# The barrier at the end of cross-attention, met without GpSimd's drain, in a Mamba-2, cross-attention and mixture-of-experts layer

### Which function is being tuned?

```python
x = x + mamba2(layernorm(x))                     # 8 heads of 64, state 128, in-projection 256 -> 1288
x = x + cross_attention(layernorm(x), ctx)       # 16 heads of 16, 361 keys, mask
xf = layernorm(x).reshape(3200, 256)             # the experts' step
topk_scores, topk_idx = jax.lax.top_k(xf @ Wg, 2)
topk_probs = jax.nn.softmax(topk_scores, axis=-1)
combine = zeros((n, 8)).at[arange(n)[:, None], topk_idx].set(topk_probs)
h = silu(einsum('nc,ech->enh', xf, W1))          # 8 experts, 256 -> 512 -> 256
y = einsum('ne,enc->nc', combine, einsum('enh,ehc->enc', h, W2))
x = x + y.reshape(x.shape)
```

### What does the change do?

The block of cross-attention is opened with `no_gpsimd_drain=True`. At its end the engines still meet at a barrier, but GpSimd no longer drains its DMA queue ahead of it. No instruction in any engine's program is changed, and the blocks of the Mamba-2 step and of the experts keep their drains.

```diff
-        block = ctx.enter_context(nc.Block())
+        block = ctx.enter_context(nc.Block(no_gpsimd_drain=True))
```

### What did one profiled run look like?

How to read it: one execution, slowest core, us unless ns; L and a number is a source line. 1 busy time by engine, 2 the same in 40 slices (tenths; PEclk the granted TensorE clock), 3 DMA queues, 4 the chain that set the end, 5 groups by cost and what they waited for, 6 DMA issues and landing times. The chain is left out here.

```text
span 1275.2 us, 28066 instructions
## 1 busy us (share of the span) xinstructions
PE 1158.0 (91%) x9931; PEld 944.1 (74%) x9931; DVE 831.7 (65%) x2718; ACT 598.6 (47%) x1234; POOL 407.6 (32%) x352
## 2 busy tenths in 40 slices
PE   4899999999958999999999999999999547999992
PEld 2566667766646888888888888888887436999992
DVE  5788888888636667768677777767767322444441
ACT  2666666666422545545545544544544212444440
POOL 1134444343441112213313323222322422444441
PEclk9899999999977999999999999999999768999996
DMA  4899980000037887787777797786784379444444
GB/s 136 184 198 199 195 175 1 1 1 1 1 89 169 199 190 173 190 225 185 204 196 186 201 238 186 200 210 168 207 214 126 129 282 307 76 77 80 79 60 124
DMA packets 171533, 193.20 MB, mean 152 GB/s; under 512 B 56569, under 2 KB 158918, under 8 KB 171334
## 3 DMA queue, kind: packets, MB, share of 16 engines
q1 hardware_dynamic: 150886, 169.78, 53.3%
q0 software_dynamic: 12304, 14.10, 6.8%
q10 hardware_dynamic: 8208, 7.53, 2.2%
HBM read 126.94 MB, written 94.37 MB: 174 GB/s over the span
## 5 line engine op out<-in xcount | busy, mean ns | idle before, releaser
L1374 DVE CUSTOM_DVE_ANT_0 scored<-psum_c,bias_row 100x362 f32<-100x362 f32 x512 | 263.2, 533 | 89.4 <-PE psum_c L1031 79.6
L1220 ACT ACTIVATE probs<-psum_c 121x800 f32<-121x800 f32 (+1 forms) x192 | 160.9, 838 | 75.0 <-PE psum_c L1056 74.9
L1031 PE MATMUL psum_c<-keys,queries 96*100 96x362 f32 x512 | 177.0, 375 | 8.2 <-DMA queries<-query_turn 6.8
L1052 PE MATMUL psum_c<-queries,keys 96*121 96x256 f32 (+1 forms) x768 | 160.8, 291 | 0.0
L296 PE MATMUL psum_m<-u_t,w_in 128*128 128x400 f32 x320 | 128.9, 537 | 8.7 <-DVE acc L543 8.6
L2043 POOL DMA_INDIRECT acc_scratch<-y,x x57 | 88.2, 1547 | 144.0 <-DMA acc_scratch<-y,x 112.2
L1056 PE MATMUL psum_c<-shift,shift_w 116*121 116x400 f32 (+1 forms) x384 | 133.4, 347 | 0.8 <-DVE shift L1383 0.8
L1052 PEld LDWEIGHTS psum_c<-queries,keys 96*121 96x121 f32 (+1 forms) x768 | 130.0, 184 | 1.7
L1031 PEld LDWEIGHTS psum_c<-keys,queries 96*100 96x100 f32 x512 | 82.9, 167 | 46.7 <-DVE row_max L1374 28.1
L1293 POOL TENSOR_TENSOR ctx_lo<-ctx_raw,ctx_hi 128x724 fp32r<-128x724 f32 x32 | 55.9, 1746 | 171.0 <-ACT ctx_hi L1184 171.0
L543 DVE SCALAR_TENSOR_TENSOR acc<-psum_m,conv_w,acc 128x396 f32<-128x396 f32 x144 | 88.6, 624 | 25.9 <-ACT acc L408 22.2
(11 more groups left out here) (222 smaller groups left out, 2634.5 us busy)
## 6 DMA issues: line engine op xcount, KB each, us to landing
keys<-key_turn SPq DMA_DIRECT2D x96, 362.0 KB, 5.7
slot_scratch<-in_empty SPq DMA_DIRECT2D x3, 8643.0 KB, 96.2
w_f<-split_scratch SPq DMA_DIRECT2D x8, 2048.0 KB, 17.5
key_turn<-k_hi SPq DMA_DIRECT2D x32, 362.0 KB, 5.1
key_turn<-k_lo SPq DMA_DIRECT2D x32, 362.0 KB, 6.3
ctx_raw<-in_ctx_t SPq DMA_DIRECT2D x32, 361.0 KB, 6.5
queries<-query_turn SPq DMA_DIRECT2D x192, 50.0 KB, 6.0
ws_raw<-in_w SPq DMA_DIRECT2D x16, 512.0 KB, 7.0
```

Of the source, the lines that this page charges most:

```text
L1031: pe.matmul(psum[0:L, KV + (h + 1) % 2, 0:CP], queries[p][:, r, j * L:(j + 1) * L], keys[p][:, r, :], start=True, stop=True).then_inc(pe_m ...
L1052: pe.matmul(out[:, QW * j:QW * (j + 1)], keys[p][:, 2 * g + j, cols], queries[p][:, 2 * g + j, :], start=j == 0, stop=False)
L1220: act.activation(probs[pr][0:rows, c, :].rearrange("p (a b) -> p a b", b=2 * L), score_pairs(psum[0:rows, first:first + 2, :].rearrange("p ...
L1374: dve.tensor_tensor_reduce(out=scored[h % 2][:], in0=psum[0:L, KV + (h + 1) % 2, 0:CP], in1=bias_row[:], scale=1.0, scalar=-3e38, op0=ALU. ...
```

### What were the times without the change?

| | |
|---|---|
| device time, median of 3 | 1275.15 us (1273.15 to 1276.16) |
| the profiled execution: its own time, its span | 1276.97 us, 1275.2 us |
| PE busy | 1158.0 us (91%) |
| PEld busy | 944.1 us (74%) |
| DVE busy | 831.7 us (65%) |
| ACT busy | 598.6 us (47%) |
| POOL (GpSimd) busy | 407.6 us (32%) |

### What happened to the run time?

Faster: a run takes 0.64% less time than it did.

| | before | changed |
|---|---|---|
| device time, median | 1275.15 us (5 executions, 1273.15 to 1277.0) | 1268.31 us (5 executions, 1266.93 to 1269.22) |
| the profiled execution: its own time, its span | 1276.97, 1275.2 us | 1268.32, 1266.5 us |

The ratio is 0.9936, with a 95% interval of 0.992 to 0.9953. It is faster by 6.8 us by the medians and by 8.2 us by the ratio (1275.15 x 0.0064).

A forecast was written before the change was run, and what follows sets the result against it. The passage from attention to the experts was taken as the bound, with GpSimd last and its drain costing 4.5 us. The whole chain moves forward by that: 1275.15 - 4.5 = 1270.6 us, between 1267.5 and 1274.0 us.

The forecast's parts named there:

- the drain costs about 4.5 of the 4.9 us: Passage from attention to experts: no engine works for 4.90 us; some 4.5 us are the drain, a barrier alone 0.35 us.
- The change takes that away and leaves the barrier: End of attention: the 4.5 us of drain go, the barrier stays, and the whole chain behind it moves forward by 4.5 us.
- the barrier's 0.35 us after the Mamba-2 step: After the Mamba-2 step, with no GpSimd transfer in flight, ScalarE goes on 0.35 us after the last instruction: a barrier is short.
- The claim that GpSimd comes last: End of attention: GpSimd's final scatter starts at 1008.34 us, its program is done at 1009.33 us, last of the engines.
- the undrained landing needn't be paid again: Group 6's scatters have nearly twenty microseconds until ScalarE's wait looks at them, so their landing costs nothing again.
- an unemptied queue and the earlier load of weights might take 1 to 2 us back: Behind the barrier: weights load while scatters still land, and GpSimd's queue isn't empty at the next scatters; perhaps 1 to 2 us.

### Why was the prediction wrong?

The prediction expected 1270.6 us, between 1267.5 and 1274.0 us, from 4.5 us that the drain costs. Measured were 1268.31 us, and a ratio of 0.9936, by which 1275.15 us become 1267.0 us, below the range. The direction was right, and so was the price of the drain; where the barrier opens was wrong, and with it one term of the sum was missing.

The main cause of the measured gain is that the barrier no longer holds the next block back until GpSimd's scatters are issued and drained. In the kernel before, GpSimd idled for 8.26 us between the last scatter of attention and the first of the experts: 4.9 us until the barrier opened, and 3.4 us in which the next block's ranks worked out where to scatter. In the changed kernel it idles for 0.30 us, and the first load of slots comes 7.6 to 7.8 us earlier, counted from GpSimd's last power, an instruction ahead of all that the change touches. With the drain left out and GpSimd held at the barrier until its scatters had been executed, only 4.5 us of the gain were left.

Two rows of the kernel before bear on this, VectorE's last work in attention and the cast of the first positions behind the barrier:

```profile
1004.45 0.18 DVE L1727 COPY gates<-psum_c 100x24 f32<-100x24 f32 x1
...
1017.13 0.16 DVE L1772 CAST pos<-pos_f 100x6 int32<-100x6 f32 x1
```

The steps of the prediction one by one:

- That the drain costs about 4.5 of the 4.9 us between GpSimd's last scatter and the next block: right. With GpSimd made to wait, without a drain, until its scatters are executed, the next block begins 0.5 us after the last one, and the kernel takes 1270.52 us, 4.5 us less than the kernel before beside it. The landing alone is less than that: with GpSimd made to wait for it, without a drain, the next block begins 2.18 us after the last scatter's end.
- "The change takes that away and leaves the barrier", from which followed that the chain behind starts at the end of GpSimd's program, 1009.33 us: this step failed. The barrier is left, but it doesn't meet GpSimd where the last scatter ends. In the changed kernel the next block begins at 1005.39 us, 0.38 us after VectorE's last copy, and GpSimd executes scatters of attention until 1008.49 us. For these 3.1 us the ranks run beside the scatters; their positions are ready at 1008.48 us, and GpSimd goes on at 1008.79 us. Holding GpSimd back until its scatters were executed cost 3.9 us by the medians, and 3.0 to 3.2 us from GpSimd's last power to the first load of slots: that is the missing term.
- That the barrier's 0.35 us after the Mamba-2 step gives the price of a barrier: right as a price (0.43 us behind the instruction that held GpSimd back, 1005.94 to 1006.37 us), but it was added to an end that doesn't hold the barrier. The two rows above show how early the chain could go on. An estimate from them: a barrier 0.35 us after the copy's end (1004.63 us) opens at 1004.98 us, and the positions, ready 3.06 us behind the barrier there (1014.23 to 1017.29 us), are ready at 1008.0 us, before GpSimd's last scatter ends at 1009.33 us. Then all of GpSimd's idle time of 8.26 us but the usual 0.30 us goes, 8.0 us, for the 7.6 to 7.8 us that came. The claim that GpSimd comes last was read from its busy time, and with the drain gone it doesn't hold.
- The Trainium skill, in "Advanced Engine Details and Errata", section "Sequencer Loop", says that an engine's sequencer pushes an engine instruction into a queue, and that the instruction waits there for its semaphores and resources. The trace agrees: the barrier passed with two scatters not started and one running. The Trainium skill's section "Engine Queue Depths", on the same page, gives GpSimd's queue 8 places; how many scatters the barrier could pass with, no run here shows.
- That the undrained landing needn't be paid again: right. From the start of the last scatter to the first load it is 4.96 us before and 5.10 us after.
- That an unemptied queue and the earlier load of weights might take 1 to 2 us back: they didn't. Eight scatters and the landing take 14.37 us before and 14.52 us after, and the rest of the kernel 243.2 us in both.

In the changed kernel's trace the stretch is bounded by GpSimd's own scatters: twelve from 1003.36 to 1019.20 us, with 0.30 to 0.31 us between them. By this trace an even earlier barrier would move the ranks and not those; no run tried it.

### What carries over to other kernels?

What a block's end costs is not the gap behind the last engine: with a drain it is the gap and also the work of the next block that could have run beside what that engine still has queued. To price a drain's removal, look for the last instruction of every other engine, take that for the earliest start of the next block, and see when the engine with the queue runs out. It pays where the next block's first steps don't need that engine, as the 3.4 us of ranks here; where transfers need only their own semaphores, wait on these at the reader.

### What did the runs show of the hardware?

- A drain on GpSimd has a cost of its own, beyond the landing of transfers. With the last four scatters moved behind the barrier, the last transfers had ended by 1006 us, and the next block still began 4.58 us after GpSimd's last instruction; with a scatter just issued, in the kernel before, it was 4.90 us. A wait for landing in the drain's place took 2.18 us in its trace, barrier included, though the whole time of that kernel, 1274.78 us, can't be told from that of the kernel before. At the end of the Mamba-2 step, in which GpSimd issues no indirect DMA, drain and barrier together took at most 0.87 us after its last instruction (359.93 to 360.80 us), and 0.35 us after VectorE's, at 360.45 us. What the drain does in the 4.5 us, and whether earlier indirect DMAs are what makes it long, no run here settles.
- A barrier of all engines can open while indirect DMAs that GpSimd was given ahead of it are still to be executed: in both traces of the changed kernel it opened with one running and two not started. They are executed one after the other, most of them 0.99 us long and 1.29 us from start to start.
